# A gated delta-rule attention in turns: another order of its work on all engines, and of SyncE's transfers

## What was changed

It changes the order of the calls in `turn` of SyncE, GpSimd, ScalarE, VectorE and TensorE. No call is added or taken away, and no function is changed. In SyncE's queue the gates' store and the decays' rows now stand ahead of the second load of x, and the betas' rows behind it. Of the diff, SyncE and GpSimd stand here in full, ScalarE, VectorE and TensorE for the first part of the turn; the rest of the turn is reordered in the same manner.

```diff
@@ -298,13 +298,15 @@
                     load_x(u)
                 if prev:
                     store_normed(p)
-                if cur:
-                    load_residual(w)
+                if nxt2:
+                    store_gates(u)
                 if prev:
                     store_scores(p)
                 if nxt2:
-                    store_gates(u)
                     load_decays(u)
+                if cur:
+                    load_residual(w)
+                if nxt2:
                     load_betas(u)
 
@@ -411,22 +413,21 @@
                 if cur:
                     decayed_state(w, 1)
                     decayed_state(w, 2)
+                    decayed_state(w, 3)
                 if nxt:
                     compact_rows(v, 0)
                 if cur:
-                    decayed_state(w, 3)
+                    decayed_state(w, 4)
                 if nxt:
                     compact_rows(v, 1)
-                if cur:
-                    decayed_state(w, 4)
-                if nxt:
                     compact_rows(v, 2)
                 if cur:
                     decayed_state(w, 5)
                     decayed_state(w, 6)
+                if nxt:
+                    compact_rows(v, 3)
+                if cur:
                     decayed_state(w, 7)
-                if nxt:
-                    compact_rows(v, 3)
 
@@ -584,89 +585,90 @@
                 p, v, u = w - 1, w + 1, w + 2
                 if cur:
                     other_inverses(w)
+                if prev:
+                    take_projected(p, 0)
                 if nxt:
                     copies_and_squares(v, 0)
+                if cur:
+                    take_output(w, 0)
+                if prev:
+                    take_projected(p, 1)
+                    take_projected(p, 2)
+                    take_projected(p, 3)
+                if nxt:
                     inverse_norms(v, 0)
-                if cur:
-                    take_output(w, 0)
-                if prev:
-                    take_projected(p, 0)
-                    take_projected(p, 1)
+                if prev:
+                    inv_std(1, p)
                 if cur:
                     through_inverse(w, 1)
                     through_inverse(w, 2)
-                if prev:
-                    take_projected(p, 2)
-                    take_projected(p, 3)
+                if nxt:
+                    copies_and_squares(v, 1)
+                    inverse_norms(v, 1)
                 if cur:
                     through_inverse(w, 3)
-                if prev:
-                    inv_std(1, p)
-                if nxt:
-                    copies_and_squares(v, 1)
-                if cur:
                     through_inverse(w, 4)
-                if nxt:
+                    through_inverse(w, 5)
+                    take_output(w, 1)
+                if nxt:
+                    copies_and_squares(v, 2)
+                    block_diagonal_keys(v, 0)
+                    inverse_norms(v, 2)
+                if cur:
+                    through_inverse(w, 6)
+                if nxt:
+                    block_diagonal_keys(v, 1)
+                if prev:
+                    inv_std(2, p)
+                if cur:
+                    through_inverse(w, 7)
+                if nxt:
+                    copies_and_squares(v, 3)
+                    pair_decays(v)
+                    inverse_norms(v, 3)
+                    decays(v)
                     last_key_decay(v)
...
@@ -905,36 +907,40 @@
                 if prev:
                     sum_outputs(p, slice(CW - 1, CW))
                 if cur:
+                    values(w, 0)
+                if nxt:
+                    own(v)
+                if cur:
                     other_inverses(w)
-                    values(w, 0)
+                if nxt:
+                    clamp_squares(v, 0)
+                if cur:
                     states(w, 0)
-                if nxt:
-                    own(v)
-                    clamp_squares(v, 0)
+                if prev:
+                    projected_moments(p)
+                if cur:
+                    values(w, 1)
+                if prev:
+                    projected_norm(p)
+                if nxt:
+                    norm_kq(v, 0)
                     decay_differences(v)
-                if cur:
-                    values(w, 1)
-                if prev:
-                    projected_moments(p)
-                    projected_norm(p)
-                if nxt:
-                    norm_kq(v, 0)
+                    clamp_squares(v, 1)
+                if cur:
+                    states(w, 1)
+                if nxt:
                     leave_out_later(v)
-                    clamp_squares(v, 1)
                 if prev:
                     residual_moments(p)
                 if cur:
-                    states(w, 1)
+                    values(w, 2)
                 if nxt:
                     norm_kq(v, 1)
-                if cur:
-                    values(w, 2)
+                    clamp_squares(v, 2)
+                if cur:
+                    states(w, 2)
                 if nxt:
                     weigh_keys(v, 0)
-                    clamp_squares(v, 2)
-                if cur:
-                    states(w, 2)
-                if nxt:
                     norm_kq(v, 2)
                 if nxt2:
                     first_moments(u)
...
@@ -1276,139 +1279,140 @@
                     pe.wait_ge(s["w_in"], 16 * 3)
                 if cur:
                     predictions(w, 0, 0)
+                    predictions(w, 0, 1)
                 if prev:
                     out_project(p, 0)
-                if cur:
-                    predictions(w, 0, 1)
                 if nxt:
                     keys_queries(v, 0, 0)
+                    own_decays(v)
                     keys_queries(v, 0, 1)
+                if prev:
+                    out_project(p, 1)
                 if cur:
                     changes(w, 0, 0)
                     changes(w, 0, 1)
                 if nxt:
-                    own_decays(v)
                     sums_of_squares(v, 0)
                 if cur:
                     through_inverse(w, 1)
                 if prev:
-                    out_project(p, 1)
+                    out_project(p, 2)
+                    out_project(p, 3)
                 if cur:
                     through_inverse(w, 2)
-                if prev:
-                    out_project(p, 2)
+                if nxt:
+                    keys_queries(v, 1, 0)
                 if cur:
                     predictions(w, 1, 0)
                     predictions(w, 1, 1)
-                if prev:
-                    out_project(p, 3)
-                if cur:
+                if nxt:
+                    keys_queries(v, 1, 1)
+                if cur:
+                    changes(w, 1, 0)
                     through_inverse(w, 3)
                 if nxt:
-                    keys_queries(v, 1, 0)
-                if cur:
+                    sums_of_squares(v, 1)
+                if cur:
+                    changes(w, 1, 1)
                     through_inverse(w, 4)
                 if nxt:
-                    keys_queries(v, 1, 1)
-                if cur:
-                    changes(w, 1, 0)
-                    through_inverse(w, 5)
-                if nxt:
-                    sums_of_squares(v, 1)
-                if cur:
-                    through_inverse(w, 6)
-                    through_inverse(w, 7)
-                    changes(w, 1, 1)
-                if nxt:
                     keys_queries(v, 2, 0)
-                    keys_queries(v, 2, 1)
                 if cur:
                     predictions(w, 2, 0)
                     predictions(w, 2, 1)
+                    through_inverse(w, 5)
+                if nxt:
+                    keys_queries(v, 2, 1)
+                if cur:
+                    through_inverse(w, 6)
                 if nxt:
                     sums_of_squares(v, 2)
                 if cur:
...
```

More of the change, by code:

```diff
@@ L426, in turn @@
                     decayed_state(w, 6)
-                    decayed_state(w, 7)
                 if nxt:
                     compact_rows(v, 3)
+                if cur:
+                    decayed_state(w, 7)
             def finish(p):
@@ L634, in turn @@
                 if nxt:
-                    block_diagonal_keys(v, 1)
-                    inverse_norms(v, 3)
                     take_lower(v, 1)
-                    take_lower(v, 0)
                 if cur:
                     take_output(w, 3)
+                if nxt:
+                    take_lower(v, 0)
                 if prev:
                     take_normed(p, 0)
+                if cur:
+                    take_output(w, 4)
+                if prev:
+                    take_normed(p, 1)
+                    take_normed(p, 2)
                 if nxt2:
                     take_x(u, 0)
```

(127 more changed lines are left out.)

22 lines of the change are left out of this document (5 added, 17 removed).

## What the kernel has to compute

```python
def attn(x, Wqkv, Wg, bg, Wb, bb, Wout):          # 8 sequences x 1024 rows x 256, 16 heads of 16
    qkv = (x @ Wqkv.T).reshape(B, T, 3, H, DH)
    q, k, v = l2norm(qkv[:, :, 0]), l2norm(qkv[:, :, 1]), qkv[:, :, 2]
    alpha, beta = sigmoid(x @ Wg.T + bg), sigmoid(x @ Wb.T + bb)
    def step(S, t):
        Sk = einsum('bhij,bhj->bhi', S, k[t])
        S = a[t] * (S - b[t] * outer(Sk, k[t])) + b[t] * outer(v[t], k[t])
        return S, einsum('bhij,bhj->bhi', S, q[t])
    return scan(step, 0, rows) @ Wout.T

x = x + layernorm(attn(layernorm(x)))
x = x + layernorm(ffn(layernorm(x)))              # 8 experts, each takes its 1024 best rows
```

## The kernel as it stood

| what | value |
|---|---|
| time, median of 3 runs | 1957.13 us (1953.5 to 1969.38) |
| profiled execution, its own time | 1941.76 us |
| its span | 1940.0 us |
| granted TensorE clock, mean of the span | 0.844 |
| start of the gates' store in two turns that follow each other | 716.17 and 868.42 us |
| gates' store, decays' rows, betas' rows in that first turn, start | 716.17, 722.45, 723.76 us |

### Its profile

The page is one execution under the profiler, slowest core; times in us unless marked ns, Lnnn a source line. Parts: engine busy times, 40 slices in busy tenths (PEclk is TensorE's granted clock), DMA queues, the critical chain, the costliest instruction groups (busy, mean ns, idle before and its releaser), DMA issues. The chain is left out here.

```text
span 1940.0 us, 80725 instructions
## 1 busy us (share of the span) xinstructions
PE 1513.6 (78%) x37666; PEld 1040.0 (54%) x37666; DVE 1127.2 (58%) x2679; ACT 627.2 (32%) x941; POOL 458.0 (24%) x400
## 2 busy tenths in 40 slices
PE   4767788787887788888888776743399999999960
PEld 2345565565565565565465455522266666666650
DVE  2573776875874785686685585546624354343226
ACT  1434234234233243334334323120222322223207
POOL 1110212212212212211121121110432333333227
PEclk9887868979878878889888787665599999999985
DMA  2120021121111111112111100142324443323138
GB/s 66 49 48 26 20 54 47 49 50 48 42 43 47 41 36 53 53 28 58 58 29 47 54 20 16 58 155 68 115 39 122 128 119 82 84 78 84 22 83 286
DMA packets 107579, 126.38 MB, mean 65 GB/s; under 512 B 23020, under 2 KB 98540, under 8 KB 107116
## 3 DMA queue, kind: packets, MB, share of 16 engines
q1 hardware_dynamic: 94956, 104.42, 17.8%
q0 software_dynamic: 12288, 16.79, 5.1%
HBM read 86.32 MB, written 43.25 MB: 67 GB/s over the span
## 5 line engine op out<-in xcount | busy, mean ns | idle before, releaser
L1931 PE MATMUL e_pO<-w,hT 128*128 128x256 f32 x1024 | 224.3, 380 | 6.2 <-ACT hT L1745 6.2
L1920 PE MATMUL e_pH<-yT,w 128*128 128x512 f32 x512 | 224.6, 597 | 0.9 <-ACT yT L1730 0.9
L1931 PEld LDWEIGHTS e_pO<-w,hT 128*128 128x128 f32 x1024 | 193.4, 190 | 38.5 <-ACT hT L1745 12.8
L1850 DVE TENSOR_TENSOR O<-e_pO,b 128x256 f32<-128x256 f32 x64 | 27.1, 423 | 274.1 <-PE e_pO L1931 274.1
L386 POOL TENSOR_TENSOR GST<-ST_bd,eGC 128x256 f32<-128x256 f32 x128 | 79.9, 631 | 405.1 <-DVE ST_bd L761 405.1
L1706 POOL DMA_INDIRECT acc_scr<-O,idx x64 | 110.9, 1733 | 214.7 <-DVE O L1852 210.4
L1920 PEld LDWEIGHTS e_pH<-yT,w 128*128 128x128 f32 x512 | 97.3, 191 | 118.0 <-issue 116.4
L1135 PE MATMUL pp<-xnT,w_sb 128*128 128x512 f32 x256 | 148.3, 721 | 8.4 <-DVE K_rows L774 5.8
L746 DVE SCALAR_TENSOR_TENSOR V2T<-chain,parmask,VT_bd 128x128 f32<-128x128 f32 x256 | 75.7, 336 | 132.1 <-PE chain L1059 131.4
L1059 PE MATMUL chain<-M,V_bd 32*32 32x32 f32 x8192 | 113.8, 205 | 34.2 <-issue 34.1
L1745 ACT ACTIVATE hT<-e_pH,b_sb 128x512 f32<-128x512 f32 x128 | 88.0, 687 | 159.6 <-PE e_pH L1920 159.6
(11 more groups left out here) (213 smaller groups left out, 2651.9 us busy)
## 6 DMA issues: line engine op xcount, KB each, us to landing
X<-in_x SPq DMA_DIRECT2D x64, 256.0 KB, 2.9
R<-g_scr SPq DMA_DIRECT2D x16, 512.0 KB
RB<-g_scr SPq DMA_DIRECT2D x16, 512.0 KB
x_scr<-A SPq DMA_DIRECT2D x32, 256.0 KB, 2.5
xf_scr<-XF SPq DMA_DIRECT2D x32, 256.0 KB, 2.9
w<-in_fc1T SPq DMA_DIRECT2D x8, 1024.0 KB, 5.0
w<-in_fc2T SPq DMA_DIRECT2D x8, 1024.0 KB, 7.6
x_sb<-x_scr SPq DMA_DIRECT2D x8, 1024.0 KB, 12.9
```

The source lines that it names most:

```text
L1920: last = mm(pH[n % NPH][:], w1[i][:, k, c * P:(c + 1) * P], yT[i][:, k, z * 512:(z + 1) * 512], start=k == 0, stop=k == KD - 1)
L1931: last = mm(pO[n % 3][:, 0:D], hT[:, c, t * P:(t + 1) * P], w2[i][:, c, :], start=c == 0, stop=c == FC - 1)
```

## A guess before measuring

The prediction took the order of TensorE and VectorE waits as the bound, with no engine full. Of 10.7 us of waits a turn, 2.3 us kept over some 7.5 turns gave 17 us, so 1940 us, range 1898 to 1985 us.

## On the chip

Run time went up by 1.3%.

The changed kernel took 1972.29 us (median of 20 runs) against 1948.16 us (20 runs of the kernel before, taken beside it): ratio 1.0134, 95% interval 1.0113 to 1.0156. It is slower by 1.3%, some 24 us on the medians, where 1940 us, 17 us less than the 1957.13 us of the kernel before, was forecast. VectorE's running sum of the gates (`cumulate`) comes once a turn and is taken here as the mark between two turns. Between these marks, five whole turns (windows 1 to 5) took 747.9 us before and 772.4 us after, 149.6 and 154.5 us a turn; turn 0 went from 142.9 to 151.2 us. What follows these turns grew by 3.6 us only (925.6 to 929.2).

The account below looks back on a forecast made before the run.

Parts of the forecast that it names:

- The turn is set by the order in which TensorE and VectorE wait for each other: Attention turn of about 152 us: no engine is full, and the order of mutual TensorE and VectorE waits sets its length.
- The 24.9 us of idle TensorE: TensorE's idle time in 154 us of the attention, claimed to bound what any order of calls can give.
- 10.7 us of waits a turn go, 2.3 us are kept: VectorE's waits for the second prediction (5.99 us) and x (4.69 us) go; most come back elsewhere, 2.3 us stay gained.
- The net term: Gain kept per attention turn after waits come back elsewhere: 2.3 us, over some 7.5 turns 17 us.
- The queue of SyncE should cost nothing: Reordered SyncE transfers: residual's x load, taken as 9.16 us, and betas arrive in time, with 27 and about 50 us slack.
- The strongest way to the other side: clamps and ScalarE's copies wait, 4 us a turn: Chunk 0's state behind a clamp, ScalarE's inverse copies behind norms: 4 us more a turn, about 1987 us; slower by over 1%: 0.26.

## Review

### Why the prediction was wrong

**The main cause.** TensorE ran out of instructions more often in the new order: of the 174 blocks of 256 instructions in five turns it stood still for 40 before and for 60 after, 1.9 and 1.8 us each. In the two traces its idle time with no semaphore behind it rose from 17.3 to 23.6 us a turn (+6.3), its waits for other engines fell from 7.0 to 4.6 (-2.4), its busy time rose by 1.2, and the turn grew from 149.6 to 154.5 us. These stalls fall inside bursts of tiny 32x32 matmuls, 99 of the 100 at the same place of 256 instructions and ended 1.2 to 1.6 us after a packet of the instruction queue.

How much the order adds is less sure than that, as the traces differ by 36.6 us and the medians by 24: three more traces with the new order on the compute engines, or most of it, have 24.1, 23.1 and 22.2 us a turn of such idle time, but one with the old order and only the transfers reordered has 21.9. What ties the loss to the supply is an experiment: with 16 bursts a turn replaced by wide products in both orders, the stalls were 4.5 and 5.4 us a turn and the new order was 1.0% faster than the old; with part of TensorE's busy time given back it was 1.2% faster (1826.7 against 1849.5 us). The full kernels differ by 1.3% the other way. So what the order gains on semaphores it gains indeed, and the supply of instructions to dense bursts takes it back and more. This step rests on pairs of kernels that leave the block products out, which also shortens each burst itself; a kernel with every product in it and a free supply was not tried. Which calls of the new order bring TensorE to a block before the block has come was not shown one by one.

The Trainium skill, "Runtime: NRT & Kernel Launch", section on instruction fetch mechanics, says that an engine's instructions are refilled in 16 KiB blocks of 256 instructions, with the crossing mostly hidden. The step of 256 instructions between the stalls and the 16.4 KB per packet agree with the block. That the crossing is mostly hidden holds for 134 of 174 blocks before and 114 of 174 after, stalls under 0.7 us left aside; the others cost 1.9 and 1.8 us each on the mean, some 10% and 14% of the turn, and there the measurement decides.

**"The turn is set by the order in which TensorE and VectorE wait for each other."** This is the step that failed. The prediction took the turn as set by these waits alone. The 24.9 us of idle TensorE in a 154 us stretch were read as room that an order could win from semaphores. Only 7.0 us a turn were such waits; 17.3 us were issue stalls, which stood in the list of waits as the largest entries of TensorE. They were not looked at as something that an order can change.

**"10.7 us of waits a turn go, 2.3 us are kept."** The 2.3 us were a guess that no row gave. The waits named did shrink: for predictions from 14.0 to 3.3 us a turn (70.2 to 16.4 us over five turns), for x from 4.2 to 2.0. But VectorE's waits for sums of squares rose from 4.0 to 11.8, and those for the own decays, the projected rows and the gates came to 13.6 from 1.4. VectorE's idle time went from 44.0 to 48.2 us a turn. The net term had the wrong sign: -2.3 us a turn were expected, and the traces have +4.9, the medians +24 us in all, 3.2 us in each of the 7.5 turns reckoned with.

**"The queue of SyncE should cost nothing."** Near enough for the changed kernel: with the old queue put back alone it stood at 1.0154 (1.0078 to 1.0231) against 1.0134, so nothing was won back. Too short on the transfer itself: the second load of x took 16.0 us instead of the 9.2 that was carried over, now that it is issued right behind the decays' rows; the slack of its reader covered it. In the old compute order the new queue alone cost 0.4% (1.0009 to 1.0075), which the prediction had not allowed for.

**"The strongest way to the other side: clamps and ScalarE's copies wait, 4 us a turn."** The size was near (+4.9 in the traces, +3.2 by the medians), and clamps did wait. But these waits are not what makes the new order lose: with the instruction stream thinned the clamps' wait halved, the other new waits stayed, and the new order won. The outcome that this rival stood for, slower by over 1%, had been given 0.26. Late gates, one such wait of 3.7 us a turn, were removed alone: the ratio was 1.0115 (1.0051 to 1.0179), not separable from 1.0134. Putting back the old order of VectorE, TensorE and ScalarE behind the chunk products gave 1.0087 (1.0057 to 1.0118), so by the middle values a third of the loss comes from there, and the rest from the first part of the turn or from the orders of SyncE and GpSimd.

### What to carry to other kernels

Split the idle time of the bounding engine into semaphore waits and issue time before an order is judged: here 70% of TensorE's idle time had no semaphore behind it, and a new order can make that part grow while the waits that it was drawn up against shrink. Where an engine runs bursts of very short instructions, count instructions per stretch as one counts bytes; wide operations between the bursts should give the stream time to catch up, which was not tried by itself. And to see whether an order loses by its dependencies or by its instruction stream, thin the stream in both orders and compare the two with each other.

### What the runs showed of the hardware that was not expected

A burst of 128 matmuls of 32x32 with their weight loads runs in 1.3 to 1.9 us, and the stalls inside such bursts took mostly 1.5 to 2.5 us, up to 4.5: a stall costs as much again as the burst. The stalls of at least 0.7 us come at one place of every 256 instructions of TensorE (99 of 100 in the two traces), and end 1.2 to 1.6 us after a packet of 16.4 KB in the instruction queue; a block's packet itself took 1.0 us (median). With that place taken as the start of a block, in the same five turns of all ten traces no packet started more than 299 instructions before TensorE reached its block (median 139 in the kernel before, 123 in the changed one), where 256 instructions of a tiny burst pass in 1.3 to 1.9 us. Cutting TensorE's matmuls from 37,666 to 22,786 made the kernel of before 5.3% faster (0.9428 to 0.9503) with 97% of its TensorE busy time (1472.6 of 1513.6 us), though without the block products; the packets of the instruction queue went from 296 to 179.
